# A recommender tower on one core: TensorE's tile loop written out, a sixth one-hot table, and another order of the last two tiles

**Profiler page.** One profiled execution on the slowest core, in us unless ns is written; L12 is line 12 of the kernel. 1 busy time (PEld: TensorE's weight loads), 2 busy tenths in 40 slices (PEclk: granted clock), 3 DMA queues, 4 the chain that ended last, 5 costly groups with the idle time before them and its releaser, 6 DMA issues.

```text
span 287.2 us, 10491 instructions
## 1 busy us (share of the span) xinstructions
PE 257.7 (90%) x4425; PEld 216.5 (75%) x4425; DVE 164.9 (57%) x680; ACT 152.2 (53%) x347; POOL 169.8 (59%) x174
## 2 busy tenths in 40 slices
PE   1999999843899689999995899999999999996897
PEld 0344444743799589899895898998999898996795
DVE  3999799899999991738270865644554800000000
ACT  8345689873516844547552345566447442176203
POOL 5777777777777777777777777777777100000000
PEclk9999999995999955999999559999999999998599
DMA  5991010041301430106204401053043024004200
GB/s 150 316 297 18 11 16 11 16 105 36 82 14 16 105 104 14 19 14 135 73 18 102 108 11 18 14 119 90 15 104 106 7 51 130 2 14 110 62 2 1
DMA packets 29332, 18.94 MB, mean 66 GB/s; under 512 B 4180, under 2 KB 27589, under 8 KB 29286
## 3 DMA queue, kind: packets, MB, share of 16 engines
q1 hardware_dynamic: 23910, 15.50, 19.8%
q0 software_dynamic: 5376, 2.76, 6.1%
HBM read 13.13 MB, written 5.12 MB: 64 GB/s over the span
## 4 chain that ended last, share of the span: by engine, by line
PE 83%; issue 7%; ACT 6%; DVE 2%; DMA 1%; SPq 0%; ACTq 0%; DVEq 0%
PE pC L725 26%; PE pZ L733 22%; PE pC L686 8%; PE pX L737 5%; PE pZ L737 4%; PE pY L788 4%; PE pX L788 3%; ACT CS_ODD L585 3%; PE pZ L702 3%; PE pY L733 2%; PE pY L702 2%; PE pX L702 1%; ACT arena L562 1%; DVE P L411 1%; PE pY L798 1%
## 5 line engine op out<-in xcount | busy, mean ns | idle before, releaser
L384 POOL DMA_INDIRECT E<-in_tbl,ids_now x126 | 125.7, 998 | 38.4 <-issue 38.1
L585 ACT COPY CS_EVEN<-pC 74x288 f32<-74x288 f32 (+1 forms) x64 | 44.7, 815 | 32.5 <-PE pC L725 32.4
L725 PE MATMUL pC<-BD,P 64*64 64x54 f32 (+1 forms) x1536 | 44.7, 240 | 10.9 <-issue 8.0
L725 PEld LDWEIGHTS pC<-BD,P 64*64 64x64 f32 (+1 forms) x1536 | 42.3, 156 | 14.1 <-issue 12.7
L384 POOL DMA_INDIRECT E<-in_tbl,ids_all x42 | 43.4, 1032 | 14.5 <-issue 12.5
L585 ACT COPY CS_ODD<-pC 74x288 f32<-74x288 f32 (+1 forms) x64 | 43.5, 812 | 15.3 <-PE pC L725 15.3
L725 PE MATMUL pC<-BD,arena 64*64 64x54 f32 (+1 forms) x1536 | 37.4, 228 | 4.2 <-issue 3.3
L725 PEld LDWEIGHTS pC<-BD,arena 64*64 64x64 f32 (+1 forms) x1536 | 35.0, 140 | 6.5 <-issue 4.9
L506 DVE TENSOR_TENSOR P<-XT 128x32 f32<-128x32 f32 (+6 forms) x104 | 33.2, 390 | 0.1
L506 DVE TENSOR_TENSOR arena<-arena 128x32 f32<-128x32 f32 (+6 forms) x104 | 33.2, 391 | 0.1
L733 PE MATMUL pZ<-CS_ODD,arena 128*128 128x128 f32 x208 | 29.4, 300 | 0.0
(11 more groups left out here) (84 smaller groups left out, 313.0 us busy)
## 6 DMA issues: line engine op xcount, KB each, us to landing
arena<-packed SPq DMA_DIRECT2D x8, 448.0 KB
packed<-CS_EVEN SPq DMA_DIRECT2D x4, 510.0 KB
packed<-CS_ODD SPq DMA_DIRECT2D x4, 510.0 KB
E<-in_tbl,ids_now POOLq DMA_INDIRECT x126, 2.4
CS_EVEN<-in_hot_ids SPq DMA_DIRECT2D x5, 256.0 KB, 5.0
W2T<-in_cw SPq DMA_DIRECT2D x4, 320.0 KB
A<-in_w_top SPq DMA_DIRECT2D x2, 512.0 KB
E<-in_tbl,ids_all POOLq DMA_INDIRECT x42, 2.4
```

The source lines that it names most:

```text
L384: nc.gpsimd.indirect_dma_start(out=E[:, s, f - HOT, :], out_offset=None, in_=tables[f], in_offset=bass.IndirectOffsetOnAxis(ap=i.bitcast(U ...
L585: nc.scalar.copy(by_sample[:, j % 2, SPAN * (j // 2):SPAN * (j // 2 + 1)], c_bank(u)[0:rows, 0:2 * SPAN * n_l].rearrange("p (i q l) -> p i ...
L725: mm = nc.tensor.matmul(c_bank(u + r)[64 * half:64 * half + c1 - c0, at_i:at_i + 2 * n_l].rearrange("p (q l) -> p q l", l=n_l), P[s][rows, ...
```

**Timings so far.**

| what | before |
|---|---|
| time, median of 3 runs | 292.02 us (291.8 to 292.84) |
| the profiled execution's own time | 288.97 us |
| its span in the profile | 287.2 us |
| TensorE matmuls busy | 257.7 us (90% of the span) |
| VectorE busy | 164.9 us (57%) |
| ScalarE busy | 152.2 us (53%) |
| GpSimd busy | 169.8 us (59%) |
| mean granted TensorE clock | 0.923 of full |

**Reference program.**

```python
e = jnp.stack([tbl_0[ids[:, 0]], ..., tbl_25[ids[:, 25]]], axis=1)     # (1024, 26, 32)
x1 = jnp.einsum('bik,bjk,hij->bhk', e, e, W1) + b1[None, :, None]       # (1024, 128, 32)
x2 = jnp.einsum('bik,bjk,hij->bhk', x1, e, W2) + b2[None, :, None]
z = jnp.sum(jnp.concatenate([x1, x2], axis=1), axis=-1)                 # (1024, 256)
h = jnp.concatenate([z, dense_ctx], axis=1)
h = jnp.maximum(h @ W_top1 + b_top1, 0.0)                               # 272 -> 512
h = jnp.maximum(h @ W_top2 + b_top2, 0.0)                               # 512 -> 256
y = h @ W_top3                                                          # 256 -> 1
```

**Modification.** TensorE's tiles 1 to 6 are now one written-out sequence of the steady form, with no loop. That takes in tile 6, so C of tile 7 stands inside Z of tile 6; behind it come the last layers of tile 6 and Z of tile 7. ScalarE follows the same order in a loop of three passes of two tiles. The last repack now waits, as the ones before it do, for Z of the tile before. A sixth table (number 22) joins the one-hot lookup, so 20 instead of 21 rows are gathered for each sample; W2 is loaded in six parts instead of five. A semaphore that nobody waited on is gone.

```diff
-HOT = 5
+HOT = 6
...
-W2_PARTS = 5
-W2_AT = [0, 5, 10, 15, 20, 26]
+W2_PARTS = 6
+W2_AT = [0, 4, 8, 12, 16, 21, 26]
...
-        spans_begun = sem("spans_begun")
...
             repack(1, 1, begin=True)
-            with sp.Fori(1, NPAIR - 1) as n:
+            with sp.Fori(1, NPAIR) as n:
                 for s in range(2):
                     repack(2 * n + s, s)
-            repack(NT - 2, 0)
-            repack(NT - 1, 1, begin=True)
...
-            with act.Fori(0, NPAIR - 2) as n:
+            with act.Fori(0, NPAIR - 1) as n:
                 for s in range(2):
                     steady(2 * n + s + 1, s)
-            steady(NT - 3, 0)
-            mlp2(NT - 3)
-            mlp3(NT - 3)
-            z_rows(NT - 2)
-            mlp1(NT - 2)
-            evict(NT - 1, 1, 1)
             mlp2(NT - 2)
-            evict(NT - 1, 1, 2)
             mlp3(NT - 2)
...
-                        pe.sem_inc(spans_begun, 1)
...
-            def steady(t, s):
-
+            for t in range(1, NT - 1):
+                s = (t + 1) % 2
                 cube(t + 1, s, 1)
                 mlp2(t - 1)
...
                 z_rest_and_mlp1(t, 1 - s)
-
-            with pe.Fori(0, NPAIR - 2) as n:
-                for s in range(2):
-                    steady(2 * n + s + 1, s)
-            steady(NT - 3, 0)
-            mlp2(NT - 3)
-            mlp3(NT - 3)
-            z_and_mlp1(NT - 2, 0)
-            cube(NT - 1, 1, 1)
             mlp2(NT - 2)
-            cube(NT - 1, 1, 2)
             mlp3(NT - 2)
             z_and_mlp1(NT - 1, 1)
...
-_HOT = [0, 3, 6, 8, 11]
+_HOT = [0, 3, 6, 8, 11, 22]
```

**Predicted.** TensorE was taken to set the time nearly everywhere from tile 1 on. Prologue, loop and end summed as 5.0 - 10.3 - 6.1 = -11.4 us on 292.0, giving 280.6 us, range 276.5 to 287.

**Outcome.** New time over old: 0.9526, so faster.

The kernel after takes 277.66 us (median of 10 executions, 276.59 to 283.31) against 291.91 us before (10 executions, 289.34 to 298.76), a ratio of 0.9526 with a 95% interval of 0.949 to 0.9562. The profiled execution of after took 276.56 us for itself, with a span of 274.4 us; before they were 288.97 and 287.2 us. One execution of each kernel was far slower than its others (283.31 and 298.76 us), and the ratio is of the others.

The account below looks back on a forecast made before the run.

Parts of the forecast that it names:

- 5.0 us more in the prologue: Before the first Z: the sixth table's extra TensorE groups and VectorE one-hots delay the fold TensorE waits for; 5.0 us charged.
- 10.3 us less for TensorE's loop: At TensorE's back edge: 4.06 us standing and slow matmuls behind it go when written out; 4.1 + 6.2 = 10.3 us.
- 6.1 us less at the end: From the last C alone through the last Z: mixing and full clock save 2.9 + 3.2 = 6.1 us.
- C of the last tile mixed into Z of the one before: From 236.97 to 267.26 us: 30.3 us become one 23.9 us tile and 3.5 us of small layers; 2.9 us less.
- a last Z at full clock: Last Z: takes 8.68 us at half clock, against 6.00 us for tile 6's; keeping full clock saves 3.2 us.
- the small layers behind the mixed step: Between the mixed 23.9 us tile and the last Z: charged at 3.5 us.
- the over 3 us for which TensorE stands in the last C: Last C, alone for 15.67 us before the change: over 3 us idle while ScalarE empties banks.
- The last tile's round trip through memory: At the end: some 10 us, should fit under about 12 us of work.
- the slow first pass stays: TensorE's first loop pass, after tile 1's stalls: its slowness stays, so no gain was counted there.
- the gathers it saves: Table lookup: 8 of 168 gathers saved; they end at 222 us, ahead of TensorE, so they give nothing.
- The feared way to the other side: ScalarE's loop jump or straight-code fetch stops TensorE some 4 us in three or four tiles, half-clock behind: about 300 us; slower 0.08.

**Why the prediction was right, and where it was off.**

The prediction was 280.6 us, from 5.0 us more in the prologue, 10.3 us less for TensorE's loop and 6.1 us less at the end. The time is 277.66 us, inside the range of 276.5 to 287, and 14.25 us less than before where 11.4 us less was forecast.

**The main cause is the loop's back edge, and it was sized well.** Before, TensorE stood for 4.06 us at the end of the loop's first pass and then ran 128 matmuls in 8.32 us instead of 4.39 us. The forecast took the difference of the two tile steps, 10.3 us; across that place the trace of after has 10.24 us less. With the loop alone put back into the kernel after, the time went from 277.66 to 288.86 us; with a loop of three passes, thus two back edges, to 302.75 us. One of the four executions with the loop put back took only 283.46 us, 5.8 us more than after, at a mean granted clock of 0.958 where after has 0.956. The standing by itself, with no slow matmuls behind it, would cost as much (5.84 us in the trace of another execution), but this one left no trace.

**What the back edge costs is the standing and then the clock.** With the loop put back and the stores to memory moved past the jump, the gap fell from 4.25 to 1.65 us, because a packet of code started 1.1 us before TensorE ran out of work and no longer 1.5 us after it, at the end of the stores' traffic; a second gap of 2.12 us stayed, and so did the half clock, and the time was 287.34 us. In both traces, with the stores at their place and moved, the first matmul comes 2.75 us after the start of that packet of 16 KB. The Trainium skill says in "Runtime: NRT & Kernel Launch", section "Instruction fetch mechanics", that code comes in 16 KiB blocks by DMA, and that a taken branch to a target outside the present window must wait for its block. The traces agree with it by that packet and its 2.75 us. With no jump at all but a wait of 2.43 us at the same place, the granted clock fell to 0.58 over the next 7.3 us, and the time was 285.75 us, 8.1 us more than after. About half of the loop's price is therefore TensorE's clock and not the jump: 6.2 of 10.3 us in the trace of before, 5.6 of 11.5 us with the loop put back.

**The end was right in kind and undersized.** The forecast was 2.9 us for C of the last tile mixed into Z of the one before, and 3.2 us for a last Z at full clock. The traces show 3.61 us and 3.26 us. The 0.7 us too few lie in the first: the small layers behind the mixed step were charged at 3.5 us and took 2.8 us (254.93 to 257.74 us), as 0.64 us of the 3.5, the first four matmuls of a Z, belong to the last Z and were counted twice. With the serial end alone put back the kernel took 282.47 us, 4.8 us more than after. That is less than the traces of before and after give, since the half clock behind the gaps was shorter in that run (granted clock of the last Z 0.85, before 0.77). One reading was wrong though it left the sum alone: the forecast laid the over 3 us for which TensorE stands in the last C to ScalarE emptying banks, but 1.75 us of them, ahead of the matmul at 263.82 us, are a gap for which the trace names no engine, and a packet of code starts 2.3 us before that matmul. The last tile's round trip through memory held TensorE nowhere, as forecast: in after it is busy for 11.79 of the 11.80 us of the last Z.

**The sixth table is a loss, as forecast.** The fold on VectorE, which TensorE waits for, moved 5.3 us later (5.0 forecast), and Z of tile 0 5.9 us later, as the transposes behind the fold with ScalarE's copies of them took 7.28 us instead of 6.58 us. C of tile 1 and the step behind it then took 1.65 us less than before, which the forecast had taken as unchanged ("the slow first pass stays"). That part is not shown to be the table's, and at least partly luck of the profiled execution: these two stages took 40.99 us in after and 42.64 us before, but 42.54 us in the kernel with the added wait of 2.43 us and 39.25 us in the one with the serial end put back, both with six tables and the same code for TensorE up to that point. With the table taken out again Z of tile 0 began 5.5 us earlier, and the kernel took 274.95 us in the median, 2.7 us less than after; its two faster executions took 272.63 and 273.06 us, 4.8 us less than the 277.65 us of after without its execution of 283.31 us. That the gathers it saves give nothing held: in neither trace does a step wait for a late one.

**The feared way to the other side did not come.** It was that ScalarE's loop or the fetch of so much straight code would stop TensorE in several tiles. ScalarE's loop of three passes and the written-out code cost the steady steps nothing: the steps of tiles 2, 4 and 5 took 71.82 us, before 71.75 us.

**The rest of the miss is in the base.** The stages add up to 12.8 us of span. The medians differ by 14.25 us, because the execution of before that was profiled took 288.97 us, 2.9 us under its median, while that of after was 1.1 us under its own. A sum taken from one profile and set on a median carries such a difference; here it was 1.8 us. The forecast's own terms were short by 1.4 us of span: 1.65 us for the two stages behind Z of tile 0, where chance has its part, and 0.8 us at the end, against 0.9 us too little charged up to Z of tile 0.

What stays open: whether the execution of 283.46 us with the loop put back really had no slow stretch (one of 24 executions of before was as short, 284.95 us, at a granted clock of 0.940 against 0.906 to 0.918 in the six others timed with it); and whether the code packet waits for its turn behind the stores or only for bandwidth, which no run here separates.

**What to carry to other kernels.**

Where one engine sets the time nearly everywhere, look at its back edge: a gap marked "issue" there, with slower matmuls behind it, is worth the gap plus the slow stretch, and writing the loop out brought back both here. Price any stand of TensorE by what follows it: 2.43 us of waiting cost 7.4 us here. Before a part of a difference between two traces is put down to a change, set a third trace with the same code beside it: two stages of the same code differed by 1.5 us here. An engine's work that stands alone at the end (C of the last tile) is best mixed into the stage before it, as the steps ahead of it already were; a part that shortens an engine that has slack (gathers, here) and lengthens one that has none (VectorE in the prologue) is a cost even inside a change that wins.

**What the runs showed of the hardware.**

A wait for code seems not to be only a matter of jumps. In the written-out C of tile 0, before, the chain has a gap without a releaser:

```profile
62.27 2.85 issue
65.12 0.68 PE pC L725 x27
```

and the DMA view of before, 61 to 63 us in slots of 50 ns, has the packet of code at the tail of the stores of C:

```profile
GB/s 143 195 164 184 195 174 184 205 154 195 164 154 174 174 174 184 133 184 195 256 205 164 164 123 93 103 82 62 92 92 72 51 61 72 103 41 102 62 349 21
```

The spike at 62.90 us stands among falling traffic, and the next matmul comes 2.2 us later. A spike with a matmul 2.3 us behind it also stands at the gaps before the matmuls of 98.70 us (spike at 96.40 us) and 263.82 us (spike at 261.50 us) of before, and at both gaps in C of the kernel after with the sixth table taken out (spikes at 63.05 and 97.00 us). At 96.40 and 97.00 us the stores run on at nearly the same rate behind the spike, so there it isn't at their tail. All these gaps lie in C standing alone, with nothing or only the small layers between its matmuls; no gap of this size stands in a step in which C is mixed with Z, other than behind a back edge or the added wait, though the same stores run there too. This is a reading of traces: no run took the stores away from a C that stands alone.

The Trainium skill's page "Runtime: NRT & Kernel Launch", section "Instruction fetch mechanics", calls the crossing of a 16 KiB boundary mostly hidden. The traces agree for the mixed steps away from a jump, and these gaps of 1.55 to 3.6 us are the exceptions that they show.

The other unexpected number is how short a stand of TensorE came before the lower level of the clock: 2.43 us, with the clock at 1.00 through the stand itself and at 0.58 over the 7.3 us behind it.
